# Output projection of a second attention moved behind the products of probabilities and values

**Trace summary.** One profiled execution on the slowest core, in us unless ns is written; L12 is line 12 of the kernel. 1 busy time (PEld: TensorE's weight loads), 2 busy tenths in 40 slices (PEclk: granted clock), 3 DMA queues, 4 the chain that ended last, 5 costly groups with the idle time before them and its releaser, 6 DMA issues.

```text
span 677.2 us, 12383 instructions
## 1 busy us (share of the span) xinstructions
PE 654.9 (97%) x4078; PEld 445.2 (66%) x4079; DVE 387.3 (57%) x949; ACT 308.3 (46%) x596; POOL 193.3 (29%) x216
## 2 busy tenths in 40 slices
PE   8999999999999999899999899999999999999993
PEld 8677677677674443488887546657556777777682
DVE  4788877878833643888978558222434444444431
ACT  3454345345355545587887441110433444444520
POOL 3100000000000000598677103661023234333324
PEclk9999999999999999999999799999999999999997
DMA  9772000000007000000392001332644567676643
GB/s 294 208 226 56 0 1 0 0 0 0 0 17 233 0 0 9 2 2 3 108 380 75 31 1 40 130 114 95 194 110 107 122 173 180 178 180 179 155 107 39
DMA packets 54109, 63.50 MB, mean 94 GB/s; under 512 B 11394, under 2 KB 38100, under 8 KB 54066
## 3 DMA queue, kind: packets, MB, share of 16 engines
q1 hardware_dynamic: 46146, 52.68, 24.1%
q0 software_dynamic: 7920, 10.27, 9.1%
HBM read 46.12 MB, written 16.65 MB: 93 GB/s over the span
## 4 chain that ended last, share of the span: by engine, by line
PE 90%; POOL 3%; DVE 3%; issue 2%; ACT 1%; DMA 1%; POOLq 0%; SPq 0%; ACTq 0%; DVEq 0%
PE ps L636 80%; PE ps L639 9%; POOL masks L571 1%; POOL masks L568 1%; DMA early<-in_wk 1%; DVE stats L1915 0%; POOL out_rows L594 0%; ACT work L1421 0%; POOL masks L569 0%; ACT work L1498 0%; DVE x_rows L2202 0%; POOLq L155 0%; POOL rstd L528 0%; DVE maxes L2050 0%; DVE work L2056 0%
## 5 line engine op out<-in xcount | busy, mean ns | idle before, releaser
L636 PE MATMUL ps<-middle,work 128*128 128x256 f32 (+5 forms) x856 | 173.4, 411 | 1.2 <-ACT work L1421 0.8
L636 PEld LDWEIGHTS ps<-middle,work 128*128 128x128 f32 (+1 forms) x856 | 113.0, 163 | 49.2 <-issue 30.2
L1421 ACT ACTIVATE work<-ps 128x512 f32<-128x512 f32 (+1 forms) x202 | 81.5, 442 | 135.8 <-PE ps L639 125.0
L594 POOL DMA_INDIRECT out_rows<-masks x43 | 68.6, 1595 | 144.3 <-DMA out_rows<-masks 57.9
L636 PE MATMUL ps<-work,late 128*32 128x128 f32 (+2 forms) x928 | 100.3, 314 | 0.0
L636 PEld LDWEIGHTS ps<-work,late 128*32 128x32 f32 (+1 forms) x928 | 82.9, 148 | 20.3 <-issue 12.5
L636 PE MATMUL ps<-early,late 128*128 128x512 f32 (+2 forms) x192 | 77.8, 608 | 0.3 <-ACT early L1571 0.3
L636 PE MATMUL ps<-late,work 32*128 32x154 f32 (+2 forms) x528 | 76.2, 397 | 1.6 <-DVE work L2245 1.6
L639 PE MATMUL ps<-consts_sb,work 128*128 128x128 f32 (+1 forms) x520 | 76.1, 275 | 1.7 <-DVE work L1925 1.5
L639 PEld LDWEIGHTS ps<-consts_sb,work 128*128 128x128 f32 (+1 forms) x520 | 60.7, 140 | 17.9 <-issue 11.3
L528 POOL TENSOR_TENSOR rstd<-var_eps,minus_half 128x4 f32<-128x4 f32 (+1 forms) x11 | 14.3, 1304 | 196.0 <-DVE var_eps L1937 195.9
(11 more groups left out here) (256 smaller groups left out, 901.0 us busy)
## 6 DMA issues: line engine op xcount, KB each, us to landing
late<-in_w SPq DMA_DIRECT2D x36, 512.0 KB, 4.4
early<-in_w SPq DMA_DIRECT2D x16, 512.0 KB, 10.5
expert_rows<-work SPq DMA_DIRECT2D x34, 130.0 KB, 3.1
work<-expert_rows SPq DMA_DIRECT2D x34, 130.0 KB, 3.1
middle<-in_w SPq DMA_DIRECT2D x8, 512.0 KB, 8.2
out_rows<-x_rows SPq DMA_DIRECT2D x4, 512.0 KB, 3.0
x_rows<-in_x SPq DMA_DIRECT2D x2, 768.0 KB, 11.1
late<-in_ws SPq DMA_DIRECT2D x3, 512.0 KB, 3.9
```

Of the source, the lines that this page charges most:

```text
L594: pool.indirect_dma_start(out[:, :], bass.IndirectOffsetOnAxis(ap=index, axis=0), rows, None, compute_op=ALU.add).then_inc(q["e_add"], 16)
L636: return nc.tensor.matmul(o, l, r, start=start, stop=stop, **kw)
L1421: return nc.scalar.activation(o, i, ACT.Copy)
```

**Timings so far.**

| what | value |
|---|---|
| time, median of 3 (lowest to highest) | 675.38 us (674.38 to 677.45) |
| profiled execution: time, span | 679.14 us, 677.2 us |
| PE, PEld busy in the span | 654.9 us (97%), 445.2 us (66%) |
| DVE, ACT, POOL busy in the span | 387.3 us, 308.3 us, 193.3 us |
| PE, DVE, ACT, POOL busy from 308 to 320 us | 12.00, 10.91, 9.71, 9.47 us |
| the same from 354 to 365 us | 11.00, 8.78, 8.41, 8.18 us |
| the same from 365 to 376 us | 7.59, 8.84, 7.12, 6.32 us |
| granted clock of PE in these three | 1.00, 1.00, 0.97 |
| chain that ended last | PE 90%, POOL 3%, DVE 3% |

**Computes.**

```python
def _L1_xattn_ref(src, tgt, attention_mask, Wq, Wk, Wv, Wo):
    q = (tgt @ Wq.T).reshape(b, t, H, HD).transpose(0, 2, 1, 3)      # H = 16, HD = 16
    k = (src @ Wk.T).reshape(b, s, H, HD).transpose(0, 2, 1, 3)
    v = (src @ Wv.T).reshape(b, s, H, HD).transpose(0, 2, 1, 3)
    scores = jnp.einsum('bhtd,bhsd->bhts', q, k) / np.sqrt(HD)
    scores = jnp.where(attention_mask[:, None, None, :], scores, -jnp.inf)
    out = jnp.einsum('bhts,bhsd->bhtd', jax.nn.softmax(scores, axis=-1), v)
    return out.transpose(0, 2, 1, 3).reshape(b, t, d) @ Wo.T

x = x + jnp.tanh(g_xattn[0]) * _L0_xattn_ref(_layernorm(x), ctx, ctx, mask, ...)
x = x + jnp.tanh(g_ffn[0]) * _L0_ffn_ref(_layernorm(x), ...)
x = x + jnp.tanh(g_xattn[1]) * _L1_xattn_ref(ctx, _layernorm(x), mask1, Wq, Wk, Wv, Wo)
x = x + jnp.tanh(g_ffn[1]) * _L1_ffn_ref(_layernorm(x), ...)
```

**Change tried.** The projection of a round comes behind the products. It writes the upper half of bank 6, where the turned inverses stood until they were copied out, instead of the upper half of bank 7, and has a semaphore of its own, `a_pm`. `a_qm` now counts the queries alone, so that the copy of the queries no longer waits for the projection. The turning of the inverses waits for the residual sum of the tile before, and the residual sum comes behind the reciprocals on VectorE. Two semaphores of the setup are joined into one (`pool_fill`).

```diff
-        su_mm ... bo_done su1_mm su1_dve va_fill ld_va mask_done mrow_done
+        su_mm ... bo_done su1_mm su1_dve ld_va pool_fill mrow_done
-        a_xn a_tx a_xt a_qm a_q a_sc a_sub ...
+        a_xn a_tx a_xt a_qm a_pm a_q a_sc a_sub ...
...
             def columns1(i, k):
                 n = 2 * i + k
                 after(pe, q["a_q"], n)
-                after(pe, q["a_res"], n - 3)
                 pe.wait_ge(q["a_xn"], n + 1)
...
             def inverses(i, k):
                 t = 2 * i + k
                 pe.wait_ge(q["a_wide"], t + 1)
+                after(pe, q["a_res"], t)
...
-            def queries(i, k, last=False):
+            def queries(i, k):
...
-                if last:
-                    done.then_inc(q["a_qm"], 1)
+                done.then_inc(q["a_qm"], 1)

             def projection(i, k):
                 n = 2 * i + k
                 pe.wait_ge(q["a_att"], n - 2)
-                after(pe, q["a_res"], n - 3)
                 for m in range(KD):
-                    done = mm(ps[:, 7, D:2 * D], xa[:, KD + m, :], wo1s[:, m, :], m == 0, m == KD - 1)
-                done.then_inc(q["a_qm"], 1)
+                    done = mm(ps[:, 6, D:2 * D], xa[:, KD + m, :], wo1s[:, m, :], m == 0, m == KD - 1)
+                done.then_inc(q["a_pm"], 1)
...
             def step1(i, k, p1=True, p2=True, nxt=True):
...
                 if p1:
                     trans_p(i, k - 1, "a", "_exp", (2,))
+                if p1:
+                    pv1(i, k - 1)
                 if p2:
                     projection(i, k + 1)
-                if p1:
-                    pv1(i, k - 1)
...
             def ev_inverses(i, k):
                 t = 2 * i + k
                 act.wait_ge(q["a_tx"], widened_at(t))
-                act.wait_ge(q["a_qm"], t + 3)
+                after(act, q["a_pm"], t)
...
-            def res1(i, k, last=False):
+            def res1(i, k):
                 tile = tile_of(i, k)
-                dve.wait_ge(q["a_qm"], 2 * i + k + 4)
-                if not last:
-                    dve.wait_ge(q["a_q"], 2 * i + k + 4)
-                v.scalar_tensor_tensor(xs[:, tile, :], ps[:, 7, D:2 * D], gate[:, 1:2], xs[:, tile, :],
+                dve.wait_ge(q["a_pm"], 2 * i + k + 1)
+                v.scalar_tensor_tensor(xs[:, tile, :], ps[:, 6, D:2 * D], gate[:, 1:2], xs[:, tile, :],
...
-            def step1(i, k, last=False):
+            def step1(i, k):
                 soft(i, k, "a", lambda: between(i, k - 2))
-                res1(i, k - 2, last)
                 recip1(i, k - 1)
+                res1(i, k - 2)
```

More of the change, by code:

```diff
@@ L308, in build @@
         dve_seq act_seq pool_seq var_done rstd_done gate_done
-        su_mm su_kv su_wsum su_shift su_w su_w2 su_pa su_pb su_ea su_ed su_turn su_ta su_td bo_done su1_mm su1_dve va_fill ld_va mask_done mrow_done
+        su_mm su_kv su_wsum su_shift su_w su_w2 su_pa su_pb su_ea su_ed su_turn su_ta su_td bo_done su1_mm su1_dve ld_va pool_fill mrow_done
         n_seed_mm n_seeds n_pick n_seed n_xn n_tx n_xt n_sc n_sub n_exp n_p n_tp n_pt n_pv n_res
         f_xn f_tx f_ev f_gcx f_gmm f_gact f_cpl f_l1 f_l2 f_l3 f_l4 f_a1 f_a2 f_a3 f_tanh f_a4 f_prod f_sum f_upd f_half f_bt f_res
-        a_xn a_tx a_xt a_qm a_q a_sc a_sub a_exp a_tp a_pt a_den a_rden a_wide a_pv a_att a_res a_shift
+        a_xn a_tx a_xt a_qm a_pm a_q a_sc a_sub a_exp a_tp a_pt a_den a_rden a_wide a_pv a_att a_res a_shift
         r_xn r_tx r_ev r_lg r_lgT r_lgx r_lgc r_e r_esc r_mask r_rank r_pos r_zero r_row r_scat0 r_scat1
@@ L402, in _ @@
             sp.wait_ge(q["su1_dve"], 2)
-            sp.wait_ge(q["va_fill"], 1)
+            sp.wait_ge(q["pool_fill"], 1)
             for h, block_n, row, token, n in value_pieces():
@@ L509, in _ @@
             pool.dma_start(mrow_u8[:], mask1).then_inc(q["ld_mask"], 16)
-            nc.gpsimd.memset(va.rearrange("p b n e -> p (b n e)"), 0.0).then_inc(q["va_fill"], 1)
+            nc.gpsimd.memset(va.rearrange("p b n e -> p (b n e)"), 0.0).then_inc(q["pool_fill"], 1)
             nc.gpsimd.memset(mhalf[:], -0.5).then_inc(q["pool_seq"], 1)
             pool.wait_ge(q["ld_con"], 16)
-            nc.gpsimd.tensor_copy(id_bf, ident[0:NK, 0:NK]).then_inc(q["mask_done"], 1)
+            nc.gpsimd.tensor_copy(id_bf, ident[0:NK, 0:NK]).then_inc(q["pool_fill"], 1)
             pool.wait_ge(q["ld_mask"], 32)
-            nc.gpsimd.tensor_scalar(mlhs[:], mask_u8[:], BIG, -BIG, ALU.mult, ALU.add).then_inc(q["mask_done"], 1)
+            nc.gpsimd.tensor_scalar(mlhs[:], mask_u8[:], BIG, -BIG, ALU.mult, ALU.add).then_inc(q["pool_fill"], 1)
             pool.wait_ge(q["su_shift"], 2)
@@ L662, in _ @@
             project(1, 0)
-            pe.wait_ge(q["mask_done"], 2)
+            pe.wait_ge(q["pool_fill"], 3)
             pe.wait_ge(q["su_kv"], 1)
@@ L1053, in _ @@
             net4(5, (6, 5))
-            queries(0, 0, last=True)
+            queries(0, 0)
             scores1(0, 0)
@@ L1058, in _ @@
             keep_warm(1, 6)
-            queries(0, 1, last=True)
+            queries(0, 1)
             pe.wait_ge(q["f_tanh"], 12)
@@ L1067, in _ @@
             trans_p(0, 0, "a", "_exp", (0, 1))
-            queries(1, 0, last=True)
+            queries(1, 0)
             pe.wait_ge(q["a_pt"], 2)
@@ L1085, in _ @@
                 trans_p(0, n - 1, "a", "_exp", (2,))
+                pv1(0, n - 1)
                 projection(0, n + 1)
-                pv1(0, n - 1)
             pe.wait_ge(q["f_res"], 4 + len(LATE_ROWS))
@@ L1120, in _ @@
             trans_p(TB - 1, 1, "a", "_exp", (1, 2))
+            pv1(TB - 1, 1)
             projection(TB - 1, 3)
-            pv1(TB - 1, 1)
             pe.wait_ge(q["a_sub"], 4 * T)
@@ L2286, in step1_out @@
                 ffn_row(*LATE_ROWS[n - 1], 4 + n % 2, n + 4)
+                recip1(0, n - 1)
                 res1(0, n - 2)
-                recip1(0, n - 1)
             recip1(0, 0)
@@ L2295, in _ @@
             soft(5, 0, "a", lambda: between(5, -2, 8))
+            recip1(5, -1)
             res1(5, -2)
-            recip1(5, -1)
             step1(5, 1)
@@ L2306, in _ @@
             soft(TB - 1, 1, "a", lambda: between(TB - 1, -1), whole=False)
-            res1(TB - 1, -1, True)
+            res1(TB - 1, -1)
             norm_stats(tile_of(TB - 1, -1))
@@ L2318, in _ @@
             normed(10, tiles_of[0], lambda t: xn4[:, t, :], "r_xn")
-            res1(TB - 1, 0, last=True)
+            res1(TB - 1, 0)
             norm_stats(tile_of(TB - 1, 0))
             att1(TB - 1, 1)
-            res1(TB - 1, 1, last=True)
+            res1(TB - 1, 1)
             norm_stats(tile_of(TB - 1, 1))
```

**Outcome.** Slower: a run takes 0.79% more time than it did.

The kernel after took 680.88 us (median of 10 runs, 679.09 to 683.28) where the kernel before took 675.48 us (10 runs, 673.14 to 677.45): 5.4 us more, a ratio of 1.0079 with a 95% interval of 1.0064 to 1.0094. The two profiled executions differ by 2.1 us only (spans 677.2 and 679.3 us), so spans are not subtracted here. From 372 to 392 us, in the tail, the one of before had a granted clock of 0.83 and the one of after 0.91, and from the last scores to the last projection they took 17.06 and 15.57 us; behind that the one of before took another 2.7 us longer. The rounds ahead of the tail ran at a clock of 1.00 in both and can be compared one by one.

What follows compares the result with a forecast made beforehand. The second attention was taken to run at TensorE's pace, each round lasting its matmuls plus gaps between weight loads. The sum was 675.4 + 3.0 (rounds) + 0.4 (tail) - 0.3 (last two rounds) = 678.5 us, range 674.5 to 681.5 us.

Steps and rivals of the forecast that it cites:

- The swap takes no wait away.: Second attention on TensorE: projection and products wait for the same weighted rows, whichever comes first pays; no wait removed.
- A round costs 0.23 us more: Last transposes' loads to next scores: 0.96 + 0.38 + 0.20 + 1.06 make 2.60 us against 2.37 us before.
- Thirteen rounds of that shape, 3.0 us.: Rounds of the second attention: thirteen have the shape that costs 0.23 us more, which gives 3.0 us.
- The tail costs 0.4 us and gains back 0.3 us.: Tail: tile 12's residual waits for the later projection, 0.4 us; last two rounds lose the 0.33 us gap, returning about 0.3.
- The rival: Earlier copy of queries starts exponentials earlier; first rounds win 0.2 us each over nine rounds: 673.6 us; chance of faster 0.12.

**Why the prediction was right in its direction and short in its size.**

The main cause: with the projection ahead of them, the products of probabilities and values did not have to wait for ScalarE's copy of the third group of transposed probabilities, and TensorE went from transposes to projection with almost no gap. The change put the products directly behind the transposes. With products that read other data and so need no third copy, the 13 rounds fell from 76.78 to 74.50 us, and the same edit in the kernel before moved its rounds not at all (71.85 against 71.84 us). So 2.28 us of the 4.94 us that the rounds lost is the uncovered copy, the largest share. The other 2.66 us stay without it. Most of that, 2.1 us by the rows, is one more gap between kinds of matmul in every round.

- "The swap takes no wait away." The change moved the projection behind the products, both wait for the same weighted rows, and whichever comes first pays. Right: none of the 13 rounds became shorter.
- "A round costs 0.23 us more", put together from a middle round and from the first round, in which products already followed transposes. Right where the round is undisturbed: 5.52 us against 5.29. Half is the gap between two kinds of matmul, 0.17 us between 128 x 128 transposes and 128 x 32 products where it was 0.05 us to the 128 x 128 projection, and half the wait for the copy. The Trainium skill states under "TensorEngine Tiling (Array Packing)", in the section "Key Properties", that changing the tiling mode, not just the tile, drains TensorE. The traces agree: the 0.17 us stayed with the wait for the copy taken out, and in early rounds, where the products waited for no other engine, it is there too, while the projection, of the transposes' kind, had followed them there with no gap.
- "Thirteen rounds of that shape, 3.0 us." This step failed, by its size: the 13 rounds lost 4.94 us. The prediction took one round's price for all: 0.12 us for the gap and the first round's wait for the copy, 0.17 us. But in some rounds the copy comes later, behind a normalising step that waits for VectorE's statistics, and what the projection used to hide there was much more: one round lost 0.85 us, another 0.62 us. With the copy put ahead of that step the two fell from 6.28 to 5.52 and from 6.18 to 5.86 us.
- What is left of the 4.94 us: 2.28 us are the copy, 13 gaps of 0.12 us make 1.6 us, and 1.1 us remain. Half of that is the gap again: in rounds 2 to 8 the products start 0.42 us behind the loads of the transposes and the projection had started 0.22 us behind them, so the gap costs 0.20 us there, which makes 0.6 us more. The last 0.5 us lie mainly in rounds 9 and 11, where the products wait 0.28 and 0.42 us for the weighted rows. These shares are read off the rows; no run takes them away one by one.
- "The tail costs 0.4 us and gains back 0.3 us." The first part is right: from the last scores to the first of projection and products it took 3.39 us before and 3.78 us after, as the residual sum began 0.52 us later against the scores and the weighted rows came later. The return missed by half: projection and products together take 0.30 us less in each of the last two rounds (1.77 us against 2.07), but behind the first pair TensorE then waits longer for the inverses that ScalarE spreads (2.19 us against 2.00), and behind the second 0.15 us of it is left. In two runs whose tails had a granted clock of 1.00 all through, the kernel before with ScalarE's copy put ahead of the normalising step and the kernel after with the projection left in its old bank, the tail from the last scores to the last projection took 14.43 and 14.72 us. That is 0.3 us lost where 0.1 us was forecast; a single pair of traces, so it is an indication.
- The rival, that an earlier copy of the queries would start the exponentials earlier and make the kernel faster: it did not come. In one middle round the exponentials began 4.58 us behind the scores' loads, 4.75 us before the change; they waited for VectorE's subtraction (0.47 us idle ahead of one, at 360.43) and no longer for the copy, but the rounds follow TensorE and none became shorter.
- That the projection shares a bank with the products, and that the inverses wait for the residual sum, plays no part that can be seen: with the projection left in its old bank the kernel took 681.02 us, with 76.95 us for the rounds.

Rounds and tail make 4.94 + 0.3 = 5.2 us, and 5.4 us were measured (680.88 against 675.48 us). The forecast was 3.1 us more, 678.5 us, with a range of 674.5 to 681.5 us; the measured time lies inside it by 0.6 us, so the width of the range and not the sum made it hold.

**What to carry to other kernels.**

When two pieces of work on a busy engine wait for the same thing, ask not only which of them waits, but what each of them covers: the piece between a producer and its consumer hides the copy between these two, and moving it away makes the copy's latency visible, here in 11 of the 13 rounds. Price such a move from the late rounds as well as from the regular ones, because cover is worth most where the other engine is late. Count the changes between kinds of matmul on both sides, since each has a gap of its own.

**What the runs showed of the hardware.**

The gap between two kinds of matmul goes by what runs out ahead of it. At a granted clock of 1.00 it is, in every kernel run here, 0.17 us behind 128-column transposes, 0.20 us behind the 128 x 32 products, be it the projection or the scores that follow, and 0.33 us behind the projection's 256 columns, be it the products or the scores. It was longer where the clock had fallen. From 375 to 380 us of the trace of before the granted clock was 0.53, most of that stretch at the lower of its two levels, 1.2 GHz, and the gap behind the projection was 0.65 us:

```profile
377.91 1.48 PEld L636 LDWEIGHTS ps<-work,late 128*32 128x32 f32 x32 [0.65 <-issue]
```

Whether the granted clock fell in the tail varied from trace to trace: from 372 to 392 us it was 0.83 in the trace of before and 1.00 in the trace of the same kernel with ScalarE's two steps swapped. The weight loads had the same waits in both, 2.00 and then 0.99 us, with 0.86 us of loads between them.
